# The last block of a recommendation kernel: another row-fetched tile, six chunks in place of seven, and a new order of TensorE's work

### What is the reference?

```python
h = relu(dense_x @ bw1 + bb1)                       # 2048 x 13 -> 256
x_bottom = relu(h @ bw2 + bb2)                      # -> 128
sparse_embs = emb_tables[arange(26), sparse_x]      # 2048 x 26 rows of 128 floats
combined = concatenate([x_bottom[:, None], sparse_embs], axis=1)
x_int = einsum('bfd,bgd->bfg', combined, combined)[:, rows, cols]   # pairs of 27 vectors, above the diagonal
t = relu(concatenate([x_bottom, x_int]) @ tw1 + tb1)                # -> 128
t = relu(t @ tw2 + tb2)                                             # -> 64
return sigmoid(t @ tw3 + tb3)
```

### What does the change do?

In the last block tile 9 is fetched by single rows in place of tile 12, and GpSimd gathers tile 12 as its last. The tiles are cut into six chunks, (0-3), (4-6), (7-9), (10), (11), (12), which come in order. On TensorE the dense part of the last pair's first layer and pair 14's second and third layers stand around the second chunk's transposes, and the transposes of chunk 3 stand ahead of the products of chunk 2. Products of samples 32 to 47 are one step. On ScalarE and VectorE the drains and pair 14's activations are reordered to match.

```diff
--- before.py
+++ after.py
@@ -18,6 +18,7 @@
 BANK = 512
 ROW_BYTES = 4 * P
 DIRECT = 0
+END_TILE = 9
 SP_ROWS, SP_LOADS = 72, (24, 24, 24)
 ACT_LOADS = (28, 28)
 END_SP_ROWS, EARLY_LOADS, END_SP_LOADS = 92, (24,), (24, 24, 20)
@@ -47,9 +48,8 @@
     t_chunks = [(k, min(k + BANK // P, GATHERS)) for k in range(0, GATHERS, BANK // P)]
     NT = len(t_chunks)
 
-    t_last = [(0, 4), (4, 7), (GATHERS - 1, GATHERS), (7, 9), (9, 10), (10, 11), (11, 12)]
+    t_last = [(0, 4), (4, 7), (7, 10), (10, 11), (11, 12), (12, 13)]
     p_last = [(0, 8), (8, 12), (12, 16)]
-    LAST = GATHERS - 1
     V_PIECES = (12, 12, 8)
 
     def segments(k0, k1):
@@ -283,7 +283,7 @@
             pool.wait_ge(s_rows, 6)
             for i in range(1, PAIRS):
                 gather_block(2 * i, 0, True)
-                fetched = (DIRECT, LAST) if i == PAIRS - 1 else (DIRECT,)
+                fetched = (DIRECT, END_TILE) if i == PAIRS - 1 else (DIRECT,)
                 gather_block(2 * i + 1, 1, True, [k for k in range(GATHERS) if k not in fetched])
 
         @block.scalar
@@ -381,14 +381,13 @@
                 vectors(2 * i + 1, 1, 0, t_last)
                 shared_kept()
                 vectors(2 * i + 1, 1, 1, t_last)
+                last_kept(0)
                 vectors(2 * i + 1, 1, 2, t_last)
-                last_kept(0)
                 vectors(2 * i + 1, 1, 3, t_last)
+                probability(i - 1)
                 vectors(2 * i + 1, 1, 4, t_last)
                 vectors(2 * i + 1, 1, 5, t_last)
                 last_kept(1)
-                vectors(2 * i + 1, 1, 6, t_last)
-                probability(i - 1)
                 last_kept(2)
 
             act.wait_ge(s_direct_byte, 1)
@@ -496,8 +495,8 @@
                 products_kept(1, 2 * i, 0, 0)
                 products_kept(1, 2 * i, 0, 1, range(QUADS - 1))
                 relu1(i - 1)
+                relu2(i - 1)
                 last_kept(0)
-                relu2(i - 1)
                 last_kept(1)
                 last_kept(2)
                 relu1(i, bottom_bank)
@@ -588,7 +587,7 @@
                         pe.wait_ge(s_direct_sp[1], 16 * SP_ROWS * (PAIRS // 2))
                         pe.wait_ge(s_direct_act[1], 16 * ACT_ROWS * (PAIRS // 2))
                         at = direct[:, 1, :]
-                    elif k == LAST:
+                    elif k == END_TILE:
                         pe.wait_ge(s_direct_sp[2], 16 * END_SP_ROWS)
                         pe.wait_ge(s_direct_act[2], 16 * (P - END_SP_ROWS))
                         at = direct[:, 2, :]
@@ -696,21 +695,19 @@
                 last_transposes(0)
                 layer1(i - 1, 0)
                 last_products(0, 0, 0, 4)
+                layer2(i - 1, False)
+                last_layer1_dense(i)
                 last_transposes(1)
+                layer3(i - 1)
                 last_products(1, 0, 4, 8, end=True)
                 last_transposes(2)
-                layer2(i - 1, False)
                 last_transposes(3)
-                last_products(2, 2, 15, 16)
-                last_products(3, 1, 8, 11)
+                last_products(2, 1, 8, 12, end=True)
                 last_transposes(4)
-                last_products(4, 1, 11, 12, end=True)
-                last_layer1_dense(i)
+                last_products(3, 2, 12, 13)
                 last_transposes(5)
-                last_products(5, 2, 12, 13)
-                layer3(i - 1)
-                last_transposes(6)
-                last_products(6, 2, 13, 15, end=True)
+                last_products(4, 2, 13, 14)
+                last_products(5, 2, 14, 16, end=True)
                 last_layer1(i)
                 layer2(i, False)
                 layer3(i)
```

More of the change, by code:

```diff
@@ L746 @@
     turns = samples // PAIR
-    fetched = [per_pair * t + per_pair // 2 + DIRECT for t in range(1, turns)] + [-1]
+    fetched = [per_pair * t + per_pair // 2 + DIRECT for t in range(1, turns)] + [END_TILE - per_block // P]
     hid, emb = L0_rec_bw2.shape
@@ L767 @@
     ins = {
-        "index": np.concatenate([base, base[:, [DIRECT] * (turns - 1) + [-1]], tiles[fetched].T, tiles.T], axis=1),
+        "index": np.concatenate([base, base[:, [DIRECT] * (turns - 1) + [END_TILE]], tiles[fetched].T, tiles.T], axis=1),
         "first": np.concatenate([np.asarray(r_dense_x).T, np.asarray(L0_rec_bw1)], axis=1),
```

### Where does the old version spend its time?

One profiled execution on the slowest core, in us unless ns is written; L12 is line 12 of the kernel. 1 busy time (PEld: TensorE's weight loads), 2 busy tenths in 40 slices (PEclk: granted clock), 3 DMA queues, 4 the chain that ended last, 5 costly groups with the idle time before them and its releaser, 6 DMA issues.

```text
span 519.6 us, 10527 instructions
## 1 busy us (share of the span) xinstructions
PE 369.9 (71%) x1888; PEld 305.5 (59%) x1888; DVE 280.9 (54%) x1126; ACT 88.0 (17%) x367; POOL 378.2 (73%) x406
## 2 busy tenths in 40 slices
PE   3657877768875767866678776677867677776775
PEld 1446756557754656855567665466756566665553
DVE  5156444566364566454666545465545566454852
ACT  1111121111211112021121202111121111211132
POOL 6777777777777777777777777777777777777750
PEclk9975756767596776776767777677766777777875
DMA  4222222222222222222222222222222222222110
GB/s 115 55 53 58 55 57 57 54 60 53 57 55 54 58 53 57 55 53 59 52 57 55 53 58 53 58 53 54 58 53 58 53 53 58 55 58 55 52 45 3
DMA packets 19842, 28.71 MB, mean 55 GB/s; under 512 B 10959, under 2 KB 13264, under 8 KB 19793
## 3 DMA queue, kind: packets, MB, share of 16 engines
q0 software_dynamic: 12800, 26.24, 19.4%
q1 hardware_dynamic: 4246, 1.67, 1.4%
q10 hardware_dynamic: 2760, 0.46, 0.5%
HBM read 28.31 MB, written 0.01 MB: 55 GB/s over the span
## 4 chain that ended last, share of the span: by engine, by line
POOL 52%; issue 21%; PE 15%; DMA 8%; ACTq 2%; ACT 1%; DVE 1%; POOLq 0%
POOL gathered L275 52%; DMA gathered<-in_emb,rows 8%; PE p_wide L573 8%; PE top_bank L628 2%; PE t_bank L558 2%; PE p_wide L612 1%; ACTq L340 1%; PE top_bank L655 1%; ACT vecs L295 1%; PE bottom_bank L642 1%; ACT dots L310 1%; ACTq L333 0%; ACTq L325 0%; PE t_bank L597 0%; POOLq L82 0%
## 5 line engine op out<-in xcount | busy, mean ns | idle before, releaser
L275 POOL DMA_INDIRECT gathered<-in_emb,rows x400 | 377.5, 944 | 123.9 <-issue 117.9
L469 DVE COPY dots<-p_wide 26x56 f32<-26x56 f32 x988 | 241.3, 244 | 213.3 <-PE p_wide L573 200.2
L573 PE MATMUL p_wide<-vecs 128*128 128x104 f32 x992 | 189.0, 369 | 11.9 <-ACT vecs L295 10.3
L558 PE MATMUL t_bank<-ident,gathered 128*128 128x128 f32 x389 | 108.8, 355 | 124.4 <-DMA gathered<-in_emb,rows 112.0
L573 PEld LDWEIGHTS p_wide<-vecs 128*128 128x128 f32 x992 | 177.4, 277 | 24.9 <-issue 20.9
L558 PEld LDWEIGHTS t_bank<-ident,gathered 128*128 128x128 f32 x389 | 60.4, 170 | 163.9 <-DMA gathered<-in_emb,rows 137.5
L295 ACT COPY vecs<-t_bank 128x494 f32<-128x494 f32 (+5 forms) x329 | 77.0, 299 | 382.8 <-PE t_bank L558 280.6
L628 PE MATMUL top_bank<-dots,tw_pair 128*128 128x128 f32 x210 | 37.1, 349 | 0.0
L628 PEld LDWEIGHTS top_bank<-dots,tw_pair 128*128 128x128 f32 x210 | 36.5, 269 | 0.0
L531 PE MATMUL bottom_bank<-first_sb 13*128 (+1 forms) x64 | 11.8, 306 | 4.1 <-DMA first_sb<-in_first 4.1
L531 PEld LDWEIGHTS bottom_bank<-first_sb 13*128 13x128 f32 x64 | 8.7, 193 | 6.6 <-DMA first_sb<-in_first 4.1
(11 more groups left out here) (37 smaller groups left out, 55.1 us busy)
## 6 DMA issues: line engine op xcount, KB each, us to landing
direct<-in_emb SPq DMA_DIRECT2D x1172, 0.5 KB
direct<-in_emb ACTq DMA_DIRECT2D x876, 0.5 KB
gathered<-in_emb,rows POOLq DMA_INDIRECT x400, 3.0
tw_pair<-in_pair_weights SPq DMA_DIRECT2D x1, 448.0 KB, 4.5
square_sb<-in_square SPq DMA_DIRECT2D x1, 227.5 KB, 3.0
index_sb<-in_index SPq DMA_DIRECT2D x1, 195.0 KB, 3.1
direct_at<-direct_byte SPq DMA_DIRECT2D x9, 0.5 KB, 3.6
first_sb<-in_first SPq DMA_DIRECT2D x1, 117.0 KB
```

Of the source, the lines that this page charges most:

```text
L275: nc.gpsimd.indirect_dma_start(gathered[:, par, k, :], None, table, bass.IndirectOffsetOnAxis(rows[:, b * GATHERS + k:b * GATHERS + k + 1] ...
L469: last = nc.vector.tensor_copy(to, at)
L558: last = nc.tensor.transpose(t_bank[c % 2][:, (k - k0) * P:(k - k0 + 1) * P], at, ident[:])
L573: last = nc.tensor.matmul(p_wide[m][:, cols:cols + QUADS * FIELDS], four.rearrange("p j f -> p (j f)"), four[:, :, 1:VECS], start=True, st ...
```

### How fast was the old version?

| | |
|---|---|
| time, median of 3 runs | 519.32 us (518.44 to 520.48) |
| profiled execution, its own time | 521.52 us |
| its span | 519.6 us |
| GpSimd busy | 378.2 us (73%) |
| TensorE matmul busy | 369.9 us (71%) |
| VectorE busy | 280.9 us (54%) |
| ScalarE busy | 88.0 us (17%) |
| mean granted TensorE clock | 0.728 |

### What happened to the run time?

About level: a run takes 0.29% less time than it did.

| | before | after |
|---|---|---|
| median | 520.24 us (20 runs, 518.44 to 520.84) | 518.5 us (20 runs, 517.37 to 519.7) |
| ratio to before | | 0.9971, 95% interval 0.9963 to 0.9979 |
| span of the profiled execution | 519.6 us | 516.7 us |

The change is worth 1.5 us by the ratio (0.0029 of 520.24; 1.1 to 1.9 by the interval; the two medians differ by 1.7), half of the 3.0 us that were forecast (519.32 to 516.3). The median of 518.5 lies above the forecast's range of 514.9 to 518.0. The three runs that the forecast started from had a median of 519.32; with 20 runs it is 520.24.

A forecast was written before the change was run, and what follows sets the result against it. GpSimd's gathers set the pace for nearly the whole span, TensorE's order the last 3.6 us. The last transpose 2.9 us earlier, near 505.2, with 4.03 us and the tail unchanged behind it, gave 516.3 us, range 514.9 to 518.0.

The forecast's parts named there:

- The forecast's own sum of 2.9 us: Last block on TensorE: the last transpose comes 2.9 us earlier, near 505.2 instead of 508.10, and what follows stays.
- the order, not the data, set the last microseconds: End of the kernel: the last gathered rows land near 504.5, TensorE transposes them at 508.10; its order sets these 3.6 us.
- the last transpose near 505.2: Last block on TensorE: after the matmuls end at 504.5, a transpose (0.4) and one group (0.3 to 0.5, overlapped) precede it.
- The eight matmuls behind them: Four groups on TensorE behind tile 10: six matmuls took 1.61 us, so eight take about 2.1 us, to 504.5.
- Products of samples 16 to 31 end near 500.7, 0.2 us later than before.: TensorE's products in the last block end near 500.7, only 0.2 us later than before the change.
- the clock, read from one profile: TensorE's clock falls as before, 1.00 in 494 to 499, 0.61 in 499 to 504; held full longer, about 0.8 us more gain.
- VectorE's drain of the third chunk ends before the last products do, and costs nothing.: VectorE's copies of the third chunk's products take 2.5 us from 504.5, end before the last products, and add no time.
- the 4.03 us that were carried over: From the last transpose (508.10) to the layer at 512.13: 4.03 us, taken as unchanged, then the same tail.
- The strongest way to the other side: Reordered work drops TensorE's clock some four us earlier, giving back 2.5 us, for about 518.9; no chance of its own given.

### Why was the prediction wrong?

**The main cause.** The order of the layers gave back half of the gain. Pair 14's second layer, with the dense part behind it, was put ahead of the second chunk's transposes, whose tiles had landed. The two take about 1.0 us on the chain that ended last (0.40 and 0.62 in the changed kernel), and where VectorE was late TensorE also waited for layer 2's input (0.59 us there). With this move alone the kernel before became 1.3 us slower (ratio 1.0025, interval 1.001 to 1.004). With everything in the change but this move it became 2.9 us faster (ratio 0.9945, 0.9927 to 0.9964), where the whole change brought 1.5 us (0.9971, 0.9963 to 0.9979). The difference, 1.4 us (between two batches of runs, and with intervals that just overlap), agrees with the 1.3 us of the move alone. With only the transposes put back ahead of layer 2, and the products ahead of the dense part, the changed kernel became about 1.2 us faster.

**How far off.** The forecast was 516.3 us, and 518.5 was measured, 2.2 us more. Some 0.9 us of this is the start: 519.32 from three runs, 520.24 from twenty. The rest is the gain, 1.5 us (1.7 by the medians) in place of 3.0. The forecast's own sum of 2.9 us gives 516.4 from its start, not 516.3, which changes nothing.

**Right in kind: the order, not the data, set the last microseconds.** The forecast said that TensorE reached the last tile 3.6 us after it had landed, and that fewer rounds and transposes ahead of products would take most of that away, with the last transpose near 505.2. In the changed kernel's profile it stood at 505.42, before at 508.10. What the fetch of tile 9, the chunk less and the order of transposes and products are worth each was not split.

That 505.42 comes so near 505.2 is luck. The products of samples 16 to 31 ended 1.7 us later than forecast. The eight matmuls behind them took 1.14 us in place of 2.1, as the clock was 1.00 in 499 to 504 where the forecast took 0.61, and the last transpose followed them in 0.15 us in place of 0.7. The 2.9 us measured for the kernel without the move of the layers equal the forecast's sum, but its profile had the last transpose at 506.04, so the sum agrees there and its terms do not.

**Wrong: "Products of samples 16 to 31 end near 500.7, 0.2 us later than before."** They ended at about 502.4. The forecast took it that pair 14's layers would fall into time in which TensorE waits for tile 6 anyway, and gave them nothing in its sum. In the profile that it read there was such time: VectorE's relu of layer 1 began at 496.70, and TensorE waited 0.76 us for tile 6, which landed at 498.17. From that profile's timeline:

```profile
...
491.54 2.03 PE L573 MATMUL p_wide<-vecs 128*128 128x104 f32 x16 [0.42 <-ACT vecs L295]
...
496.70 0.35 DVE L456 TENSOR_SCALAR top<-top_bank,square_sb 128x128 f32<-128x128 f32 x1
...
498.21 0.33 PE L597 MATMUL t_bank<-ident,gathered 128*128 128x128 f32 x1 [0.76 <-DMA gathered<-in_emb,rows]
...
```

In the changed kernel the relu ran from 498.71 to 499.06, behind 12 drains, and the three transposes, whose tiles were in at 498.2, ran at 500.05. With the transposes put ahead of layer 2, and the products ahead of the dense part and layer 3, the drains started at 501.22 in place of 502.36 in the changed kernel on the same chip, and the kernel took 517.97 us in place of 519.21 (ratios to before 0.9961 and 0.9977). The wait for VectorE is not needed for the loss: with the move of the layers alone the kernel before had no such wait in its profile, and its transposes still came behind 0.98 us of layer 2 and dense part.

The Trainium skill (TensorE: Matmul & The Clock Gate, section "Architectural detail: the array is 16× 32×32, not 1× 128×128") says that TensorE's queue is only a partial reorder window, which can pull weight loads ahead of matmuls in flight, and that VectorE and ScalarE are strictly first in, first out. The trace agrees for the matmuls: ready transposes stood until 500.05 behind layer 2 at 499.21.

**Wrong: the clock, read from one profile.** The forecast took the clock, 1.00 in 494 to 499 and 0.61 in 499 to 504, and with it the times ahead of the block, from one execution; in the changed kernel it was 0.82 and 1.00. The first profile of the kernel before had TensorE's clock at 0.91 in 489 to 494 and 1.00 in 494 to 499, its 16 products at 491.54 took 2.03 us, and the last block's first transpose began at 493.41. In a second profile of the same kernel the clock was 0.73 and 0.59 there, the same products took 3.74 us, and the first transpose began at 495.23, as in the changed kernel (3.74 us, 495.37). So the early relu and the wait for tile 6 belonged to that execution, and the kernel does not have them each time. Two windows of that first profile (columns as above: window, busy us and instructions of the engines, clock, DMA share, GB/s):

```profile
...
489.00:494.00 5.00, 3.43 (x23) 2.44 (x21) 3.98 (x17) 1.04 (x5) 3.78 (x5) 0.91 0.20 53
...
504.00:509.00 5.00, 3.62 (x13) 1.94 (x12) 2.34 (x12) 1.95 (x14) 0.00 (x0) 0.50 0.02 3
...
```

Its end was not typical either: the clock was 0.50 from 504 on, and it took 521.52 us against a median of 520.24 and a slowest of 520.84 in twenty runs (of 35 in a later batch, four were slower than 521.52). Against it, span against span, the changed kernel's profile even gives the forecast sum, 519.6 - 516.7 = 2.9 us; from the second profile of before (518.5) it is 1.8 us, near the measured 1.5. So a gain read from a slower execution than most was taken off the median of others.

**Wrong: "VectorE's drain of the third chunk ends before the last products do, and costs nothing."** VectorE ran its 32 drains without a pause for 7.29 us, and TensorE waited 2.4 us for the last of them. The last products ended by 507.34, and VectorE came to them only at 508.07. ScalarE was done with its share at 509.03, VectorE at 509.72, so VectorE's chain cost about 0.7 us. From the last transpose to the last pair's first layer it took 4.35 us (505.42 to 509.77), not the 4.03 us that were carried over. A late start of the drains therefore passed to the end nearly whole: with the drains started 1.14 us earlier, by the order of transposes and layer 2, the last pair's first layer started 1.13 us earlier (508.63 against 509.76). Moving four drains to ScalarE did not help (519.22 us against 519.21): ScalarE then ended last, at 510.35.

The Trainium skill (VectorE: DVE Perf Modes, section "The TRN2 errata — SBUF-src ops pay a fixed extra latency per instruction") gives VectorE, at 0.96 GHz, 120 cycles for a copy from PSUM to SBUF, and on top the elements per partition, divided by the factor of the perf mode. With a factor of 1 a drain of 56 elements is by that page an estimated 183 ns and one of 28 an estimated 154 ns. Here they took 250 and 198 ns in the mean, so this trace does not agree in size, and the measurement stands; it does agree that a drain of half the elements costs far more than half.

**The strongest way to the other side.** The forecast named a clock that falls four us earlier because of the reordered work, for 518.9 us. The time came near that, but not by that way: a half clock ahead of the block is in a profile of the kernel before as well, and in the changed kernel the clock was 1.00 in 499 to 504.

**Open.** The layers' move alone cost 1.3 us (0.5 to 2.1), though its trace shows the drains only 0.8 us later than in the second profile of before (502.65 against 501.85). The rest lies in the tail, where the clock fell at different times in the two profiles (0.58 in 504 to 506 against 1.00), and was not split further. The clock in the tail is a part of the times that no run holds fixed: the last pair's first layer took 1.83 us in one profile, 2.82 in another and 3.29 to 3.36 in the other six, so some of each median difference here may be the clock's. What sets the moment at which the clock changes was not tried.

### What carries over to other kernels?

Work that is to fill a gap must not stand ahead of work whose data is there: place it behind the ready work. It costs its own time there even without a wait (here 1.0 us), and a wait for another engine comes on top; ask when its input comes in other executions, and not only in the one profiled. When one engine's queue is shortened, add up the unbroken work of the next (here 32 drains, 7.3 us) from its first start; its start is then what counts. Look at two profiles of the kernel before where the granted clock differs from stretch to stretch, as a single one can show a gap that other executions do not have. Take a gain off the time of the execution that it was read from, or check first that this execution is a usual one.

### What did the runs show of the hardware?

The granted TensorE clock in the same stretch of the same kernel was 0.91 in one execution and 0.73 in another (489 to 494), and 1.00 against 0.59 in 494 to 499, with instruction streams that were the same. The same 16 matmul records took 2.03 and 3.74 us. The two executions ended 1.1 us apart all the same (spans 519.6 and 518.5), and the one with the fast run-up was the longer: its clock was 0.50 in 504 to 509, where the other's was 0.94.
